# Second attention: the rotation's and k's low parts' six large operations on VectorE, and a new order of turns

## The chip, the cores and the metric

One core of a Trainium2 chip runs the whole program. The metric is the device time of one execution in microseconds (us). Three executions of the kernel before took 3129.73, 3131.2 and 3140.07 us; the median is 3131.2 us.

## The reference, cut to what matters

The program is a chain of four layers on 4 x 1024 tokens of width 128: an attention with a feed-forward part, a gated feed-forward part, a second attention, and a mixture of experts. Only the second attention is touched. Cut to its core, it computes for each of 4 batches and 16 heads of width 64 (float32):

```
q, k, v = split(rms_norm(x) @ w_qkv.T)      # S = 1024 tokens
q, k = apply_rope(q), apply_rope(k)         # t * cos + rotate_half(t) * sin
k, v = concat([pm, k]), concat([pm, v])     # 4 persistent keys ahead
attn = softmax(where(causal, q @ k.T / 8, -max))
out  = (attn @ v) @ w_out.T
```

## The kernel before, in words

**Pairs.** The function `attention1` handles two heads at a time: 4 batches x 8 pairs of heads = 32 pairs, `n` = 0 to 31. Each engine has its own instruction queue, written by hand, and the same loop over pairs (`pairs`, two pairs per turn of the loop). In the body for pair `n` the kernel works on several pairs at once: it projects and rotates q and k of pair `ahead` = n+1, computes the plain scores and the row maxima of pair `n`, computes the transposed scores, the exponentials, the sums and the product with v of pair `before` = n-1, and finishes what is left of pair `past` = n-2.

**Turns.** A body has 14 turns, `m` = 0 to 13. Tables (`SCORES_AT`, `LOW_AT`, `QK_AT`, `TURN_AT`, `SUMS_AT`, `NORM_AT`, `OUT_AT`, `STACKS_AT`) say in which turn an engine does which piece. Every engine executes its queue strictly in the order written, and semaphores join the queues.

**TensorE (PE).** In turn m < 12 it computes transposed scores of block m for both heads (`scores_t`, lines 1071 to 1080), then the pieces the tables put there: plain scores of one of six groups of query tiles of one head (`scores`, 1045 to 1052), a projection of q or k (`proj_qk`, 1017), the sums of the exponentials of one half of the queries (`sums`, 1104), an output projection (`proj_out`, 1111), and the product with v of block m-2 (`pv`, 1092, 1095). After turn 13 it projects v (`proj_v`, 1024, 1028). `max_turn` (1058) transposes the finished row maxima of a head; it waits for the last maximum of that head.

**VectorE (DVE).** It multiplies the projection by the cosine and swaps neighbours (`rotate`, 1240 and 1241), adds exponentials up (`add`, 1296), reduces the scores to maxima (`maxima`, 1255, with a small step at 1262 behind the last group), takes q's low part (`q_low`, 1246), normalises (`normalise`, 1272), adds the output (`add_out`, 1277) and copies v (`values`, 1267).

**ScalarE (ACT).** It takes the exponentials (`exps`, 1187), the logarithm and the exponential that make the reciprocals of the sums (`reciprocals`, 1200 and 1202), copies of q and k into the operands of the scores (`stacks`, 1167), and the copy of the turned maxima (`max_rows`, 1193). SyncE (SP) sends those rows on by a DMA (`row_out`, 977) into row places of q2; the first transposed scores of the next body wait for that (`m_row`).

**GpSimd (POOL).** For each pair it multiplies the swapped q and k by the sine (1351), adds the two halves (1356), copies the persistent keys (1365) and takes k's low part for both heads (1367).

**Buffers.** Two PSUM buffers `sa` go round among projections, plain scores, output projections and v; two buffers `stp` go round among transposed scores, sums and turned maxima. PE must wait with a use of `sa` until DVE has read the use two before it, and with a use of `stp` until ACT has read the use two before it.

**Order at the seam of two bodies, before.** PE: `proj_v`, `max_turn(n, 1)`; next body: transposed scores of block 0, `sums(past, 1)`, transposed scores of block 1, `proj_qk`. ACT: `max_rows(n, 1)`; next body: two stacks, the exponentials of block 0, `reciprocals(past, 1)`, a stack. DVE: `values`; next body: the q or k work, with `normalise(past, 1)` in turn 1.

Of the kernel before, what the change touches and what calls it, by code (L numbers as in the profile page):

```python
# [12 lines left out]
ALU = mybir.AluOpType  # L13
# [773 lines left out]
def attention1(nc, d, k, hT, x_tok):  # L787
# [28 lines left out]
            for h in range(2)]  # L816
# [14 lines left out]
                 8: [(1, 0)], 9: [(1, 1)], 10: [(1, 2)], 11: [(1, 3)], 12: [(1, 4)], 13: [(1, 5)]}  # L831
    LOW_AT = {1: 0, 5: 1}
    QK_AT = {1: 0, 2: 1}
    TURN_AT = 10

    SUMS_AT, NORM_AT, OUT_AT = (7, 0), (8, 1), (9, 3)
    STACKS_AT = {-1: [(0, 0), (0, 1)], 0: [(0, 2)], 1: [(0, 3)], 2: [(1, 0)], 3: [(1, 1)], 4: [(1, 2)], 5: [(1, 3)]}
# [12 lines left out]
    with ExitStack() as ctx:  # L850
# [28 lines left out]
        max_done = sem("max_done")  # L879

# [82 lines left out]
        @block.sync  # L963
        def _(sp):
            st = Ring(TURNS - 1, ST_USES)

            def load_w(n, p):
                pair, tokens = now(sp, n % NP1), now(sp, n // NP1 * S)

                wait_if(sp, ql_done, n * 2 - 2 if not isinstance(n, int) or n >= 2 else 0)  # L970
                sp.dma_start(w[p][:], d["qkv_wT"][bass.ds(pair, 1)].rearrange("o q a b -> (o q) a b")).then_inc(w_ready[p], 16)
                sp.dma_start(hb[p][:, NPM:NPM + S], hT[:, bass.ds(tokens, S)]).then_inc(w_ready[p], 16)

            def row_out(h, p):
                use, _ = st.next()
                sp.wait_ge(st_free, use + 1)
                sp.dma_start(q2[p][h][mrow(h):mrow(h) + 1, :].bitcast(F32), mt[h][:].bitcast(F32)).then_inc(m_row[h], 16)

            def body(n, p, before, ahead):
                if n is None:  # L980
                    return
                for m in range(NB):
                    if before is not None:
                        st.next(), st.next()
                    if second(before) is not None and m == SUMS_AT[1]:
                        st.next()
                    if before is not None and m == SUMS_AT[0]:
                        st.next()
                    if m == TURN_AT:
                        row_out(0, p)  # L990
                        if not (isinstance(n, int) and n + 2 >= NPAIR):
                            load_w(n + 2, p)
                row_out(1, p)

            for p in range(2):
                load_w(p, p)
            pairs(sp, body, (st,))

        @block.tensor
        def _(pe):  # L1000
# [31 lines left out]
            def scores(n, p, h, u):  # L1032

                if u == 0:
                    pe.wait_ge(stack_done, n * 8 + 4 * h + 4)
                    pe.wait_ge(ql_done, n * 2 + h + 1)
                    pe.wait_ge(pm_done, n * 4 + 2 * h + 1)
                s = sa_use()
                for i, col, with_pm in USES[u]:
                    qi = q1[p][h][:, i * P:(i + 1) * P]  # L1040
                    first = 0 if with_pm else NPM
                    keys = (i + 1) * P + NPM - first
                    for a in range(0, keys, CH):
                        b = min(a + CH, keys)
                        last = nc.tensor.matmul(s[:, col + a:col + b], qi, kHH[p][h][:, first + a:first + b], start=True, stop=(b < keys))  # L1045
                    last = nc.tensor.matmul(s[:, col + keys - P:col + keys], idb[:], maskq[:], start=False, stop=True)  # L1046
                if u == 0:
# [12 lines left out]
            def scores_t(n, p, h, m):  # L1060

                c, j, qs = span(m)
                if m == 0:
                    pe.wait_ge(kl_done, n * 2 + h + 1)
                    pe.wait_ge(m_row[h], n * 16 + 16)
# [49 lines left out]
            def body(n, p, before, ahead):  # L1115
                uses = {}
                past = second(before)
                for m in range(NB + 2):
# [3 lines left out]
                    if past is not None and m == SUMS_AT[1]:  # L1122
                        sums(past, 1)
# [7 lines left out]
                    if before is not None and m == SUMS_AT[0]:  # L1131
                        sums(before, 0)
                    if before is not None and m == OUT_AT[0]:
                        proj_out(before, 0)
                    for h in range(2):
                        if before is not None and m >= 2:
                            pv(before, 1 - p, h, m - 2, uses[m - 2, h])
                    if n is not None and m == TURN_AT:
                        max_turn(n, 0)
                if ahead is not None:  # L1140
                    proj_v(ahead, 1 - p)
                if n is not None:
                    max_turn(n, 1)
                else:
                    sums(before, 1)
                    proj_out(before, 1)
# [7 lines left out]
        def _(act):  # L1154
# [51 lines left out]
            def body(n, p, before, ahead):  # L1206
                past = second(before)
                for m in range(-1, NB):
# [3 lines left out]
                    if past is not None and m == SUMS_AT[1]:  # L1212
                        reciprocals(past, 1)
                    if before is not None and m == SUMS_AT[0]:
                        reciprocals(before, 0)
# [3 lines left out]
                    if n is not None and m == TURN_AT:  # L1219
                        max_rows(n, 0)  # L1220
                if n is not None:
                    max_rows(n, 1)
                else:
                    reciprocals(before, 1)
# [4 lines left out]
        def _(dve):  # L1229
# [7 lines left out]
            def rotate(n, t):  # L1237
                s, _ = full()
                wait_if(dve, rope_done, n * 2 + t - 1)
                nc.vector.tensor_tensor(t1[t][:], s[:], rope[:, 0, :], ALU.mult)  # L1240
                nc.vector.stream_shuffle(sh[t][:], s[:], swap).then_inc(sa_free, 1)  # L1241

            def q_low(n, p, h):
                R, O = rows(h), other(h)
                dve.wait_ge(stack_done, n * 8 + 4 * h + 1)
# [52 lines left out]
            def body(n, p, before, ahead):  # L1298
                uses = {}
                past = second(before)  # L1300
                for m in range(NB + 2):
                    if before is not None:
# [3 lines left out]
                        if past is not None and m == SUMS_AT[1]:  # L1306
                            st.next()
                        if m == SUMS_AT[0]:
# [8 lines left out]
                    if ahead is not None and m in QK_AT:  # L1317
                        rotate(ahead, QK_AT[m])
# [8 lines left out]
                    if n is not None and m == TURN_AT:  # L1327
                        st.next()
                if n is not None:
                    st.next()  # L1330
                if ahead is not None:
                    values(ahead, 1 - p)
                if n is None:
                    normalise(before, 1)
                    add_out(before, 1)

            for t in range(2):
                rotate(0, t)
# [4 lines left out]
        def _(pool):  # L1343
            sar = Ring(TURNS - 1, SA_USES)

            def turn_half(n, t):

                use, _ = sar.next()
                wait_if(pool, kl_done, n * 2)
                pool.wait_ge(sa_free, use + 1)  # L1350
                nc.gpsimd.tensor_tensor(sh[t][:], sh[t][:], rope[:, 1, :], ALU.mult).then_inc(sin_done, 1)  # L1351
                if t == 0:
                    wait_if(pool, ql_done, n * 2)
                wait_if(pool, stack_done, n * 8)
                pool.wait_ge(sin_done, n * 2 + t + 1)
                nc.gpsimd.tensor_tensor(qk32[t][:], t1[t][:], sh[t][:], ALU.add).then_inc(rope_done, 1)  # L1356

            def low_k(n, p):
                for h in range(2):
                    R = rows(h)  # L1360
                    pool.wait_ge(stack_done, n * 8 + 4 * h + 2)
                    wait_if(pool, kl_done, n * 2 + h)
                    head = n % NP1 * 2 + h
                    for part, dst in enumerate((kHH[p][h], kL1[p][h])):
                        nc.gpsimd.tensor_copy(dst[:, 0:NPM], pmp[:, bass.ds(head, 1), part, :].rearrange("q o m -> q (o m)")).then_inc(pm_done, 1)  # L1365
                    pool.wait_ge(pm_done, n * 4 + 2 * h + 2)
                    nc.gpsimd.tensor_tensor(kL1[p][h][R, NPM:NPM + S], qk32[1][R, :], kHH[p][h][R, NPM:NPM + S].bitcast(F32),
                                            ALU.subtract).then_inc(kl_done, 1)

            def body(n, p, before, ahead):  # L1370
                def skip(count):
                    for _ in range(count):
                        sar.next()

                if n is not None:
                    low_k(n, p)
                if ahead is not None:
                    for t in range(2):
                        turn_half(ahead, t)
                if n is not None:  # L1380
                    skip(2 * len(USES))
                if before is not None:
                    skip(1)
                if second(before) is not None:
                    skip(1)
                if ahead is not None:
                    skip(1)

            for t in range(2):
                turn_half(0, t)  # L1390
            sar.next()
            pairs(pool, body, (sar,))

# [357 lines left out]
```

## Time and profile before

| | |
|---|---|
| median of 3 executions | 3131.2 us |
| profiled execution, its own time | 3133.38 us |
| its span | 3131.6 us |
| second attention, about | 1005 to 2550 us of the span |
| one pair in the steady part | 47.34 to 49.85 us |

How to read it: the span is cut by engine into busy and idle time, and an idle time is put down to the instruction that ended it. A stretch of the span can be asked for alone; a pair is taken from the first matmul of `proj_v` to that of the next.
### The profile page before, as it was taken

What the parts mean: (1) busy time and instruction counts of PE and PEld (TensorE: products, weight loads), DVE (VectorE), ACT (ScalarE), POOL (GpSimd) and SP (SyncE); (2) the same over time, 40 slices, a digit from 0 to 9 for tenths busy, and PEclk for the clock granted to TensorE, in tenths of its full rate; (3) what the DMA queues carried; (4) which work ended last, traced back from release to release, by engine and by line L of the source; (5) the groups of instructions that cost most, each with busy time, mean ns of one, the idle gap of its engine ahead of it and who ended that gap; (6) DMA issues with size and microseconds to landing.
All of it is one profiled execution on the core that took longest, in us unless ns stands there. A gap on an engine that the chain in (4) does not pass through costs nothing. (4 is left out here: it accounts for less than half of the span.)

```text
span 3131.6 us, 47866 instructions
## 1 busy us (share of the span) xinstructions
PE 2703.9 (86%) x14848; PEld 1511.7 (48%) x14848; DVE 2217.7 (71%) x3850; ACT 1628.2 (52%) x2716; POOL 628.4 (20%) x607
## 2 busy tenths in 40 slices
PE   4888888887855888999989999899898997999998
PEld 2111111115533455555555555555555556888888
DVE  6999999996656777878778787787877852332222
ACT  2899999995311344444444445444444443444443
POOL 0000000003322432323323233232232300000000
PEclk7899999998888799999999999999999998999999
DMA  5311111100001000000000000000000001000000
GB/s 158 74 31 31 30 30 30 30 0 2 7 8 39 19 10 19 9 19 19 9 19 9 19 19 9 19 9 19 19 9 19 10 1 61 5 8 5 5 4 8
DMA packets 37994, 66.49 MB, mean 21 GB/s; under 512 B 4958, under 2 KB 22503, under 8 KB 37387
## 3 DMA queue, kind: packets, MB, share of 16 engines
q1 hardware_dynamic: 37898, 65.24, 7.4%
q8 instruction: 58, 0.95, 0.1%
q14 instruction: 38, 0.30, 0.0%
HBM read 37.70 MB, written 10.49 MB: 15 GB/s over the span
## 5 line engine op out<-in xcount | busy, mean ns | idle before, releaser
L357 DVE TENSOR_REDUCE s_neg_max<-s_scores 128x1 f32<-128x1024 f32 x512 | 598.9, 1214 | 42.0 <-PE s_scores L298 34.5
L382 ACT ACTIVATE s_exps<-s_scores,s_neg_max 128x1024 f32<-128x1024 f32 x512 | 568.4, 1112 | 64.7 <-DVE s_neg_max L357 62.1
L1296 DVE TENSOR_TENSOR s_exp_sum<-s_exp_sum,s_exps 128x512 f32<-128x512 f32 (+4 forms) x768 | 520.4, 721 | 18.2 <-PE s_outT L1092 15.8
L1187 ACT ACTIVATE s_exps<-s_scoresT 128x512 f32<-128x512 f32 (+3 forms) x640 | 285.6, 470 | 453.9 <-PE s_scoresT L1072 165.3
L1255 DVE TENSOR_REDUCE s_max<-s_scores 128x1 f32<-128x132 f32 (+7 forms) x512 | 371.3, 754 | 66.5 <-PE s_scores L1046 59.8
L1071 PE MATMUL s_scoresT<-s_q,s_kHH 128*128 128x512 f32 (+3 forms) x768 | 340.2, 443 | 60.3 <-DMA s_q<-s_max_rows 54.0
L298 PE MATMUL s_scores<-s_q_stack,s_k_stack 96*128 96x512 bf16 x1024 | 317.5, 397 | 85.5 <-ACT s_exps L382 49.7
L1539 ACT ACTIVATE s_hT<-s_ps_h,s_b 128x512 f32<-128x512 f32 x288 | 193.1, 688 | 226.3 <-PE s_ps_h L1472 225.4
L312 PE MATMUL s_post_acc<-s_exps,s_v_scaled 128*32 128x512 f32 x2048 | 279.8, 620 | 22.5 <-ACT post L372 21.8
L1071 PEld LDWEIGHTS s_scoresT<-s_q,s_kHH 128*128 128x128 f32 x768 | 152.5, 199 | 292.8 <-issue 203.1
L1092 PE MATMUL s_outT<-s_exps,s_v 128*64 128x512 f32 (+3 forms) x1280 | 290.8, 490 | 0.0
L1045 PE MATMUL s_scores<-s_kHH,s_q 128*128 128x512 f32 (+3 forms) x768 | 246.9, 401 | 49.1 <-DVE s_max L1255 39.9
L1626 DVE SCALAR_TENSOR_TENSOR s_acc<-s_ps_o,s_gates,s_acc 128x128 f32<-128x128 f32 x256 | 72.1, 345 | 305.9 <-PE s_ps_o L1485 305.9
L1072 PE MATMUL s_scoresT<-s_q,s_kL 128*128 128x512 f32 (+3 forms) x768 | 278.6, 363 | 0.0
L1485 PE MATMUL s_ps_o<-s_w,s_hT 128*128 128x128 f32 x2304 | 274.9, 276 | 0.0
L1485 PEld LDWEIGHTS s_ps_o<-s_w,s_hT 128*128 128x128 f32 x2304 | 268.5, 192 | 8.5
L298 PEld LDWEIGHTS s_scores<-s_q_stack,s_k_stack 96*128 96x128 bf16 x1024 | 61.5, 99 | 431.5 <-ACT s_exps L382 380.2
L1240 DVE TENSOR_TENSOR s_t_cos<-s_scores,s_rope 128x1024 f32<-128x1024 f32 x64 | 78.3, 1224 | 170.6 <-PE s_scores L1017 170.5
L1365 POOL CAST s_kHH<-s_pm_parts 128x4 fp32r (+1 forms) x64 | 12.2, 191 | 889.5 <-ACT s_kHH L1167 889.5
L1045 PEld LDWEIGHTS s_scores<-s_kHH,s_q 128*128 128x128 f32 x768 | 140.4, 204 | 104.1 <-DVE s_max L1255 53.1
L1356 POOL TENSOR_TENSOR s_qk<-s_t_cos,s_t_sin 128x1024 f32<-128x1024 f32 x64 | 162.1, 2533 | 121.2 <-DVE s_q L1246 118.4
L1351 POOL TENSOR_TENSOR s_t_sin<-s_t_sin,s_rope 128x1024 f32<-128x1024 f32 x64 | 157.8, 2466 | 31.5 <-DVE s_t_sin L1241 26.6
(195 smaller groups left out, 4195.1 us busy)
## 6 DMA issues: line engine op xcount, KB each, us to landing
s_h_batch<-hT SPq DMA_DIRECT2D x32, 512.0 KB, 3.3
s_q_stack<-q_parts SPq DMA_DIRECT2D x48, 192.0 KB
s_k_stack<-k_parts SPq DMA_DIRECT2D x48, 192.0 KB
s_w<-qkv_wT SPq DMA_DIRECT2D x32, 192.0 KB, 2.4
k_parts<-s_qk_parts SPq DMA_DIRECT2D x40, 128.0 KB, 2.4
q_parts<-s_qk_parts SPq DMA_DIRECT2D x24, 128.0 KB, 2.4
s_w<-w1T SPq DMA_DIRECT2D x1, 2304.0 KB, 8.8
s_w<-w2T SPq DMA_DIRECT2D x1, 2304.0 KB
```

Source lines behind the costliest of these rows:

```text
L298: last = nc.tensor.matmul(ps[n % RING][:, half * CH:(half + 1) * CH], ks[p][:, h, (u % QG) * P:(u % QG + 1) * P], qs[p][:, h, half * CH:(h ...
L312: last = nc.tensor.matmul(po[32 * h:32 * h + 32, half * CH:(half + 1) * CH], vz[:, u % RING, h, :], e[:, u % RING, h, half * CH:(half + 1) ...
L357: nc.vector.tensor_reduce(nm[:, u % RING, h:h + 1], ps[n % RING][:], AX, ALU.max, negate=True).then_inc(max_ready, 1)
L382: nc.scalar.activation(e[:, u % RING, h, :], ps[n % RING][:], ACT.Exp, bias=nm[:, u % RING, h:h + 1], accum_out=den[:, u % RING, h:h + 1]) ...
L1045: last = nc.tensor.matmul(s[:, col + a:col + b], qi, kHH[p][h][:, first + a:first + b], start=True, stop=(b < keys))
L1071: nc.tensor.matmul(s[:, 0:n_q], kHH[p][h][:, keys], q1[p][h][:, at], start=True, stop=False)
L1072: last = nc.tensor.matmul(s[:, 0:n_q], kL1[p][h][:, keys], q2[p][h][:, at], start=False, stop=not diag)
L1092: last = nc.tensor.matmul(po[c][rows(h), qs], v[p][:, j, h, :], e_of[:, 0:n_q], start=(j == 0), stop=not tail, skip_group_check=True)
L1187: nc.scalar.activation(out[:, 0:n_q], stp[r][:, 0:n_q], ACT.Exp, scale=SCALE).then_inc(st_free, 1)
L1255: last = nc.vector.tensor_reduce(dst, src, AX, ALU.max)
L1296: nc.vector.tensor_tensor(esum[h][c][:, to], esum[h][c][:, to], e[h][RANK[m] % EB][:, of], ALU.add).then_inc(add_done, 1)
L1485: last = nc.tensor.matmul(ps_o[r][:, t, :], hT[r][:, f, tok], w2[:, e, f, :], start=(e > 0 and f == 0), stop=(f == NF - 1))
```

## The change

- The four multiplications by the sine and sums of the rotation (2 x 128x1024 each per pair) and k's low part of both heads (2 x 64x1024) move from POOL's queue to DVE's: `k_low` in turns 2 and 3, `sine` in turns 5 and 6, `roped` in turns 7 and 13. POOL keeps the four small copies of the persistent keys.
- Plain scores: head 1's groups 1 and 2 both in turn 9, the later ones one turn earlier (the last in turn 12). q's low parts in turns 0 and 6 in place of 1 and 5.
- `max_turn(n, 1)` stands in turn 13 ahead of that turn's `pv`, no longer behind `proj_v`.
- `sums(before, 1)` stands behind `proj_v` at the end of the body, no longer in turn 0 of the next one; on ACT `reciprocals(before, 1)` follows `max_rows(n, 1)`, ahead of the next body's two stacks and exponentials. `normalise` and `add_out` of that half move to turns 0 and 2, those of the other half to turns 9 and 11; `sums(before, 0)` stays in turn 7.
- The order of the stacks changes.

```diff
     SCORES_AT = {3: [(0, 0)], 4: [(0, 1), (0, 2)], 5: [(0, 3)], 6: [(0, 4)], 7: [(0, 5)],
-                 8: [(1, 0)], 9: [(1, 1)], 10: [(1, 2)], 11: [(1, 3)], 12: [(1, 4)], 13: [(1, 5)]}
-    LOW_AT = {1: 0, 5: 1}
+                 8: [(1, 0)], 9: [(1, 1), (1, 2)], 10: [(1, 3)], 11: [(1, 4)], 12: [(1, 5)]}
+    LOW_AT = {0: 0, 6: 1}
     QK_AT = {1: 0, 2: 1}
-    TURN_AT = 10
-    SUMS_AT, NORM_AT, OUT_AT = (7, 0), (8, 1), (9, 3)
-    STACKS_AT = {-1: [(0, 0), (0, 1)], 0: [(0, 2)], 1: [(0, 3)], 2: [(1, 0)], 3: [(1, 1)], 4: [(1, 2)], 5: [(1, 3)]}
+    TURN_AT = (10, 13)
+    SUMS_AT, NORM_AT, OUT_AT = 7, (9, 0), (11, 2)
+    STACKS_AT = {-1: [(0, 0), (0, 1)], 0: [(1, 1)], 1: [(0, 2)], 2: [(1, 0)], 3: [(1, 2)], 4: [(0, 3)], 5: [(1, 3)]}
+    STACK_NO = {piece: k + 1 for k, piece in enumerate(x for m in sorted(STACKS_AT) for x in STACKS_AT[m])}
+    SIN_AT, ROPE_AT, KLOW_AT = (5, 6), (7, 13), (2, 3)
...
# TensorE, body
-                    if past is not None and m == SUMS_AT[1]:
-                        sums(past, 1)
...
+                    if n is not None and m in TURN_AT:
+                        max_turn(n, TURN_AT.index(m))
                     for h in range(2):
                         if before is not None and m >= 2:
                             pv(before, 1 - p, h, m - 2, uses[m - 2, h])
-                    if n is not None and m == TURN_AT:
-                        max_turn(n, 0)
                 if ahead is not None:
                     proj_v(ahead, 1 - p)
-                if n is not None:
-                    max_turn(n, 1)
-                else:
+                if before is not None:
                     sums(before, 1)
+                if n is None:
                     proj_out(before, 1)
...
# ScalarE, body
                 if n is not None:
                     max_rows(n, 1)
-                else:
+                if before is not None:
                     reciprocals(before, 1)
...
# VectorE
+            def sine(n, t, use):
+                dve.wait_ge(sa_free, use + 1)
+                nc.vector.tensor_tensor(sh[t][:], sh[t][:], rope[:, 1, :], ALU.mult).then_inc(sin_done, 1)
+
+            def roped(n, t):
+                dve.wait_ge(sin_done, n * 2 + t + 1)
+                wait_if(dve, stack_done, n * 8)
+                nc.vector.tensor_tensor(qk32[t][:], t1[t][:], sh[t][:], ALU.add).then_inc(rope_done, 1)
+
+            def k_low(n, p, h):
+                R = rows(h)
+                dve.wait_ge(stack_done, n * 8 + STACK_NO[h, 1])
+                nc.vector.tensor_tensor(kL1[p][h][R, NPM:NPM + S], qk32[1][R, :], kHH[p][h][R, NPM:NPM + S].bitcast(F32),
+                                        ALU.subtract).then_inc(kl_done, 1)
...
# GpSimd
-                nc.gpsimd.tensor_tensor(sh[t][:], sh[t][:], rope[:, 1, :], ALU.mult).then_inc(sin_done, 1)
...
-                nc.gpsimd.tensor_tensor(qk32[t][:], t1[t][:], sh[t][:], ALU.add).then_inc(rope_done, 1)
...
-                    nc.gpsimd.tensor_tensor(kL1[p][h][R, NPM:NPM + S], qk32[1][R, :], kHH[p][h][R, NPM:NPM + S].bitcast(F32),
-                                            ALU.subtract).then_inc(kl_done, 1)
```

## Rows read from the trace of the kernel before

**Rows 1.** The page, busy time of each engine over the whole span

```profile
PE 2703.9 (86%) x14848; PEld 1511.7 (48%) x14848; DVE 2217.7 (71%) x3850; ACT 1628.2 (52%) x2716; POOL 628.4 (20%) x607
```

**Rows 2.** Stretches of four pairs: length, each engine's busy us (instructions), PEclk, DMA, GB/s

```profile
1585.90:1633.24 47.34, 42.66 (x231) 24.24 (x230) 38.71 (x59) 21.96 (x38) 15.58 (x10) 1.00 0.04 15
1633.24:1681.90 48.66, 44.05 (x232) 25.28 (x230) 38.92 (x59) 21.98 (x38) 15.14 (x10) 0.96 0.04 15
1681.90:1730.45 48.55, 44.06 (x232) 24.99 (x230) 38.70 (x59) 22.18 (x38) 15.58 (x10) 0.96 0.04 15
1730.45:1780.30 49.85, 45.43 (x232) 25.47 (x230) 38.78 (x59) 21.98 (x38) 15.12 (x10) 0.93 0.04 15
```

**Rows 3.** Waits from 1095.2 to 2459.8 (28 pairs): us in total, times, longest

```profile
PE s_scores L1111 <- DVE s_oT L1272: 39.4, 28, 1.5
...
PE s_scores L1045 <- DVE s_max L1255: 34.7, 28, 1.3
```

**Rows 4.** DVE's groups by shape, same 28 pairs: busy us, mean ns | idle before

```profile
L1296 DVE TENSOR_TENSOR s_exp_sum<-s_exp_sum,s_exps 128x512 f32<-128x512 f32 x224 | 235.8, 1092 | 6.2 <-PE s_outT L1092 5.1
L1296 DVE TENSOR_TENSOR s_exp_sum<-s_exp_sum,s_exps 128x260 f32<-128x260 f32 x112 | 134.7, 1243 | 0.0
L1241 DVE STREAM_SHUFFLE s_t_sin<-s_scores 128x1024 f32<-128x1024 f32 x56 | 73.5, 1312 | 0.0
...
L1240 DVE TENSOR_TENSOR s_t_cos<-s_scores,s_rope 128x1024 f32<-128x1024 f32 x56 | 68.6, 1225 | 152.6 <-PE s_scores L1017 152.6
L1246 DVE TENSOR_TENSOR s_q<-s_qk,s_q 64x1024 fp32r<-64x1024 f32 x56 | 68.3, 1220 | 8.1 <-ACT s_q L1167 6.6
...
L1262 DVE TENSOR_TENSOR s_max<-s_max,s_pm_max 128x2 f32<-128x2 f32 x56 | 20.1, 359 | 1.9
```

**Rows 5.** DVE in order of time, no POOL operation beside it: start us, us

```profile
1522.54 1.28 DVE L1296 TENSOR_TENSOR s_exp_sum<-s_exp_sum,s_exps 128x512 f32<-128x512 f32 x2
...
1533.06 0.76 DVE L1296 TENSOR_TENSOR s_exp_sum<-s_exp_sum,s_exps 128x260 f32<-128x260 f32 x2
...
1535.37 1.23 DVE L1255 TENSOR_REDUCE s_max<-s_scores 128x1 f32<-128x1024 f32 x1
1536.63 0.16 DVE L1262 TENSOR_TENSOR s_max<-s_max,s_pm_max 128x2 f32<-128x2 f32 x1
```

**Rows 6.** PE in order of time, three stretches: start us, us

```profile
1517.75 1.08 PE L1104 MATMUL s_scoresT<-s_exp_sum,s_ones 128*64 128x512 f32 x4
...
1533.56 0.66 PE L1092 MATMUL s_outT<-s_exps,s_v 128*64 128x260 f32 x4
1534.14 0.73 PE L1045 MATMUL s_scores<-s_kHH,s_q 128*128 128x512 f32 x2
...
1588.35 0.27 PE L1058 MATMUL s_scoresT<-ident,s_max 128*8 128x128 f32 x1
...
1590.95 0.49 PE L1071 MATMUL s_scoresT<-s_q,s_kHH 128*128 128x512 f32 x1 [1.80 <-DMA s_q<-s_max_rows]
...
1594.17 1.94 PE L1017 MATMUL s_scores<-s_h_batch,s_w 128*128 128x512 f32 x4
```

**Rows 7.** ACT in order of time, the seam of two bodies, and reciprocals in turn 7

```profile
1490.27 0.27 ACT L1193 ACTIVATE s_max_rows<-s_scoresT 8x128 fp32r<-8x128 f32 x1 [6.74 <-PE s_scoresT L1058]
1490.86 1.06 ACT L1167 ACTIVATE s_q<-s_qk 64x1024 fp32r<-64x1024 f32 x1 [0.32 <-issue]
1491.82 1.04 ACT L1167 ACTIVATE s_kHH<-s_qk 64x1024 fp32r<-64x1024 f32 x1
1492.77 1.24 ACT L1187 ACTIVATE s_exp_sum<-s_scoresT 128x512 f32<-128x512 f32 x2
...
1518.87 0.60 ACT L1200 ACTIVATE s_recip<-s_scoresT 128x512 f32<-128x512 f32 x1 [0.78 <-PE s_scoresT L1104]
1519.50 0.63 ACT L1202 ACTIVATE s_recip<-s_recip 128x512 f32<-128x512 f32 x1
```

**Rows 8.** POOL's last rotation operation ahead of the first pair

```profile
1019.19 3.21 POOL L1356 TENSOR_TENSOR s_qk<-s_t_cos,s_t_sin 128x1024 f32<-128x1024 f32 x1
```

More of the change, by code:

```diff
@@ L984, in body @@
                         st.next(), st.next()
-                    if second(before) is not None and m == SUMS_AT[1]:
+                    if before is not None and m == SUMS_AT:
                         st.next()
-                    if before is not None and m == SUMS_AT[0]:
-                        st.next()
-                    if m == TURN_AT:
+                    if m == TURN_AT[0]:
                         row_out(0, p)
@@ L993, in body @@
                 row_out(1, p)
+                if before is not None:
+                    st.next()
             for p in range(2):
@@ L1034, in scores @@
                 if u == 0:
-                    pe.wait_ge(stack_done, n * 8 + 4 * h + 4)
+                    pe.wait_ge(stack_done, n * 8 + max(STACK_NO[h, part] for part in range(3)))
                     pe.wait_ge(ql_done, n * 2 + h + 1)
@@ L1063, in scores_t @@
                 if m == 0:
+                    pe.wait_ge(stack_done, n * 8 + 8)
+                    pe.wait_ge(pm_done, n * 4 + 2 * h + 2)
                     pe.wait_ge(kl_done, n * 2 + h + 1)
@@ L1130, in body @@
                         proj_out(past, 1)
-                    if before is not None and m == SUMS_AT[0]:
+                    if before is not None and m == SUMS_AT:
                         sums(before, 0)
@@ L1206, in body @@
             def body(n, p, before, ahead):
-                past = second(before)
                 for m in range(-1, NB):
@@ L1211, in body @@
                             exps(before, h, m)
-                    if past is not None and m == SUMS_AT[1]:
-                        reciprocals(past, 1)
-                    if before is not None and m == SUMS_AT[0]:
+                    if before is not None and m == SUMS_AT:
                         reciprocals(before, 0)
@@ L1218, in body @@
                             stacks(n, p, h, part)
-                    if n is not None and m == TURN_AT:
+                    if n is not None and m == TURN_AT[0]:
                         max_rows(n, 0)
@@ L1222, in body @@
                     max_rows(n, 1)
-                else:
+                if before is not None:
                     reciprocals(before, 1)
@@ L1237, in rotate @@
             def rotate(n, t):
-                s, _ = full()
-                wait_if(dve, rope_done, n * 2 + t - 1)
+                s, use = full()
                 nc.vector.tensor_tensor(t1[t][:], s[:], rope[:, 0, :], ALU.mult)
                 nc.vector.stream_shuffle(sh[t][:], s[:], swap).then_inc(sa_free, 1)
+                return use
+            def sine(n, t, use):
[10 more added lines that the diff above has]
+                                        ALU.subtract).then_inc(kl_done, 1)
             def q_low(n, p, h):
                 R, O = rows(h), other(h)
-                dve.wait_ge(stack_done, n * 8 + 4 * h + 1)
+                dve.wait_ge(stack_done, n * 8 + STACK_NO[h, 0])
                 nc.vector.tensor_tensor(q1[p][h][O, :], qk32[0][R, :], q1[p][h][R, :].bitcast(F32),
@@ L1298, in body @@
             def body(n, p, before, ahead):
-                uses = {}
+                uses, turned = {}, {}
                 past = second(before)
@@ L1305, in body @@
                                 uses[m, h] = st.next()[0]
-                        if past is not None and m == SUMS_AT[1]:
-                            st.next()
-                        if m == SUMS_AT[0]:
+                        if m == SUMS_AT:
                             st.next()
@@ L1317, in body @@
                     if ahead is not None and m in QK_AT:
-                        rotate(ahead, QK_AT[m])
+                        turned[QK_AT[m]] = rotate(ahead, QK_AT[m])
+                    if n is not None and m in KLOW_AT:
+                        k_low(n, p, KLOW_AT.index(m))
+                    if ahead is not None and m in SIN_AT:
+                        sine(ahead, SIN_AT.index(m), turned[SIN_AT.index(m)])
+                    if ahead is not None and m in ROPE_AT:
+                        roped(ahead, ROPE_AT.index(m))
                     if past is not None and m == NORM_AT[1]:
@@ L1326, in body @@
                         add_out(before, 0)
-                    if n is not None and m == TURN_AT:
+                    if n is not None and m in TURN_AT:
                         st.next()
-                if n is not None:
-                    st.next()
                 if ahead is not None:
                     values(ahead, 1 - p)
+                if before is not None:
+                    st.next()
                 if n is None:
@@ L1335, in body @@
                     add_out(before, 1)
+            turned = [rotate(0, t) for t in range(2)]
             for t in range(2):
-                rotate(0, t)
+                sine(0, t, turned[t])
+            for t in range(2):
+                roped(0, t)
             values(0, 0)
@@ L1343, in _, with persistent @@
         def _(pool):
[L1344 to L1350, printed above, removed]
-                nc.gpsimd.tensor_tensor(sh[t][:], sh[t][:], rope[:, 1, :], ALU.mult).then_inc(sin_done, 1)
[L1352 to L1355, printed above, removed]
-                nc.gpsimd.tensor_tensor(qk32[t][:], t1[t][:], sh[t][:], ALU.add).then_inc(rope_done, 1)
-            def low_k(n, p):
+            def persistent(n, p):
                 for h in range(2):
-                    R = rows(h)
-                    pool.wait_ge(stack_done, n * 8 + 4 * h + 2)
-                    wait_if(pool, kl_done, n * 2 + h)
+                    pool.wait_ge(stack_done, n * 8 + STACK_NO[h, 1])
                     head = n % NP1 * 2 + h
@@ L1365, in low_k @@
                         nc.gpsimd.tensor_copy(dst[:, 0:NPM], pmp[:, bass.ds(head, 1), part, :].rearrange("q o m -> q (o m)")).then_inc(pm_done, 1)
-                    pool.wait_ge(pm_done, n * 4 + 2 * h + 2)
-                    nc.gpsimd.tensor_tensor(kL1[p][h][R, NPM:NPM + S], qk32[1][R, :], kHH[p][h][R, NPM:NPM + S].bitcast(F32),
-                                            ALU.subtract).then_inc(kl_done, 1)
             def body(n, p, before, ahead):
-                def skip(count):
-                    for _ in range(count):
-                        sar.next()
                 if n is not None:
[L1376 to L1392, printed above, removed]
+                    persistent(n, p)
+            pairs(pool, body)
 def moe(nc, d, k, x_tok, out):
```

## The prediction, made before the changed kernel was run

> **What bounds the kernel now.** The page comes first: PE is busy in 86% of the span, DVE in 71%, POOL in 20% [rows 1]. These are means over four layers, and the change touches one. So next come stretches that hold one pair each [rows 2]: the four repeat in this order through the steady part, and their mean is (47.34 + 48.66 + 48.55 + 49.85) / 4 = 48.60 us. Their busy times hardly differ; the granted clock does. The pair at a PEclk of 1.00 takes 47.34 us, the two at 0.96 take 1.2 to 1.3 us more, the one at 0.93 takes 2.5 us more. So a stretch at 1.2 GHz costs about 1.2 us, and there is one per pair on average. I call 47.34 the quiet pair and count such stretches apart.
>
> In the quiet pair DVE is busy 38.7 of 47.3 us and idle 8.6. PE's waits in the turns are two, 28 times in 28 pairs [rows 3]: for a maximum that frees a score buffer, 34.7 / 28 = 1.24 us, and for the normalised output, 39.4 / 28 = 1.41 us. Both are waits for DVE being late. A third is at the seam of two bodies: the second head's first scores wait 1.80 us for the DMA of the turned maxima [rows 6].
>
> Why is DVE late? Its adds by shape [rows 4] take 1.09 us (512 wide) and 1.24 us (260 wide): the narrower is the slower. Where POOL has nothing running, two 512-wide ones take 1.28 us together and two 260-wide ones 0.76 [rows 5], so about 0.68 and 0.42 each. The difference is time in which DVE is held up while POOL runs its large operations. Per pair that is 8 x (1.09 - 0.68) + 4 x (1.24 - 0.42) + 2 x (0.36 - 0.16) [rows 4, 5] = 3.3 + 3.3 + 0.4 = 7.0 us.
>
> **The change, part by part, per pair.**
>
> *Six operations move to DVE.* q's low part is the same shape and kind as k's: 1.22 us; 128x1024 with one operand in PSUM takes 1.225 [rows 4]. Of these the next one overlaps about 0.08, so I count 1.14: 6 x 1.14 = 6.8 us. No row has the 128x1024 operation with both operands in SBUF. Below: 1.14, as nothing in the rows is quicker at this length; above: 1.31, DVE's longest of that size, with 0.1 for a wait, 6 x 1.41 = 8.5 us. The low end is nearer, since the low part has the same operands.
>
> *Adds get short again.* 7.0 us come back, as POOL keeps only its copies. So DVE's busy time per pair stays at 38.7 + 6.8 - 7.0 = 38.5 us, at other places. POOL's 15 us [rows 2] fall to under 1 us, off every path.
>
> *The two waits on DVE go*, -1.24 and -1.41, since the held-up adds stood ahead of both. What is late next? I walked both queues from the second projection's end to the last group of scores. DVE must do 29.8 us there (rotation, two low parts of k, adds, maxima, one sum, both sines, normalise, add_out, at the lengths above and 1.00 to 1.23 for the long maxima). PE has 30.1: the quiet pair's turns without its waits and without the last products. They run neck and neck. PE comes to wait at two places, 0.1 us in turn 4 and 0.3 us in turn 9, where two groups of scores now stand together: +0.4. Anything that DVE takes beyond this is paid in full.
>
> *The turned maxima of head 1 move ahead of the last product.* PE then reaches them with only one product (0.58 us, from 1533.56 to 1534.14 [rows 6]) behind the last scores, while DVE needs about 0.3 us to see the scores, 1.23 for the maximum, 0.16 for the small step [rows 5] and 0.1 back to PE: 1.8 - 0.6 = +1.2 us of waiting. Queued behind it on PE are the product, `proj_v` and the sums. In return the DMA starts some 5 us ahead of its use and the 1.80 us wait for it is gone; SP's queue has nothing else there.
>
> *The sums of the second half move to the body's end.* In the quiet pair the seam from the end of `proj_v` (the turned maxima at 1588.35) to the next projection (1594.17) takes 5.82 us, DMA wait included [rows 6]. After, ACT meets in order: logarithm, exponential, two stacks, the exponentials of block 0; and PE's scores of block 1 need a buffer that those exponentials free. From the first matmul of the sums: the logarithm starts at 1.12 (1517.75 to 1518.87 [rows 6, 7]), the exponential 0.63 later, the stacks at 2.40, then 0.96 and 0.95 each, exponentials of block 0 at 4.31 [rows 7]. The first ends at 4.9, PE starts block 1 at 5.0, its second head at 5.5 and the projection at 6.0. So the DMA wait is exchanged for a wait on ACT of about 2.6 us without a break, and the seam takes 6.03 - 5.82 = +0.2 us. The range for this: if the two stacks were hidden, 1.9 us less; if the exponentials also wait for something on DVE, as much again as its `q_low`, 1.2 us more. I take 0.2: every piece has its row.
>
> *Other reorderings* (stacks, q's low parts, outputs a turn or two later): the stacks are done two turns or more ahead of their readers, hidden by PE's projections at 1.9 us each [rows 6]. Without that cover a stack would cost 1.05 us [rows 7]. Taken as 0.
>
> *Ahead of the first pair* POOL's chain of four operations ended at 1022.4 [rows 8]; on DVE it would end some 3.5 us earlier. I take -2.5 once, between 0 and -3.6.
>
> *Clock.* The quiet pair becomes 47.34 - 2.65 + 0.4 + 1.2 + 0.2 = 46.5 us. The row with the DMA wait shows PE standing idle at each seam, and such seams are where the clock falls in part of the pairs. After, there is an idle time of 2.6 us in its place, and one of 1.2 us amid small matmuls. I take one stretch at 1.2 GHz per pair as before, between none and two or three: 46.5 + 1.2 = 47.7 us.
>
> **Sum.** 48.6 - 47.7 = 0.9 us over 30 full pairs = 27, and 2.5 at the start: 29.5 us. The profiled execution's own time is 3133.4 us, so 3103.9; it stands 2.2 above the median of the runs shown, so 3102 us against that median.
>
> **A rule that speaks against it.** DVE's share in the quiet pair is 38.71 / 47.34 = 82%, that of weight loads 24.24 / 47.34 = 51% [rows 2]. The Trainium skill (Perfetto Trace Analysis, "Identifying the Most-Contended Engine") takes the engine of the highest occupancy for the one to relieve, and judges TensorE by weight loads; by that DVE is the bound and this change loads it. Its section "Optimizing Scalar/DVE Operations" adds that GpSimd and DVE share a read port, so that offloading between those two might not help; with that the trace agrees (1.24 us against 0.42). By the first rule alone the sum would be that of rival 4.
>
> **Rivals.**
>
> 1. *The clock stays up.* If PE's idle times fall so that none is followed by 1.2 GHz, a pair takes 46.5: (48.6 - 46.5) x 30 + 2.5 = 65.5 us, 3066 us. For it: a quiet pair exists already [rows 2]. Against: the idle time at the seam gets longer. 0.13.
>
> 2. *The clock falls more often; this one ends slower.* The place is the pair's end: 1.2 us idle in turn 13 and 2.6 us at the seam, each followed by 1.2 GHz, one of them perhaps twice. Two to three stretches give 46.5 + 2.4 = 48.9 to 46.5 + 3.6 = 50.1 us: 30 x 0.3 - 2.5 to 30 x 1.5 - 2.5, that is 3138 to 3174 us. It decides from about 1.8 stretches per pair on. For it: a pair with two exists [rows 2]. Against: two of the present idle times in the turns are gone. 0.18.
>
> 3. *DVE's queue is the bound.* With the upper price, 8.5 in place of 6.8 us, PE waits for up to 1.7 us more, and 0.9 is lost: 0 to 0.8 us slower at worst, with half of it about 3130 us. For it: 29.8 beside 30.1 us leaves no slack. Against: the row of q's low part. 0.16.
>
> 4. *The adds stay long*, because something other than POOL holds them. Then DVE is busy 38.7 + 6.8 = 45.5 us and, with its 8.6 us of idle time, a pair takes 54: 30 x 5.5 = 165, about 3295 us. Against: rows 5. 0.03.
>
> My forecast has 0.50, with a range of its own from 3085 to 3120 us (0.6 us per pair either way).
>
> **Numbers.** A measurement of this kernel can tell 0.3%, 9.4 us, from no change. Faster by more: 0.50 + 0.13 = 0.63; within: rival 3, 0.16; slower: rivals 2 and 4, 0.21. The range from 3064 to 3148 us holds rival 1, rival 3 and the lower part of rival 2; left out are the rest of rival 2, rival 4 and a better start than I count.
>
> **What would show it.** Adds at 0.68 and 0.42 us in DVE's groups, and moved operations at 1.22. No wait of PE for the normalised output; a wait of 1.2 us ahead of the second head's turned maxima; none for the DMA; 2.6 us idle ahead of block 1 for exponentials of block 0. A quiet pair of 46.5 us, PEclk per pair 0.96. I am wrong if DVE shows long waits of PE for maxima, if the seam takes more than 7 us, or if PEclk falls below 0.94.

## The result, and the profile after

| | before | after |
|---|---|---|
| median | 3130.5 us (4 runs) | 3106.5 us (4 runs, 3103.4 to 3106.7) |
| ratio | | 0.9919, 95% interval 0.9903 to 0.9936 |
| span of the profiled execution | 3131.6 us | 3104.3 us |
| a pair in the steady part | 48.6 us in the mean | 47.8 us, nearly every one |

The changed kernel is 0.8% faster, 24 us; 3102 us was forecast, 29 us less than before. The stretches of two pairs, in the columns of [rows 2] (length, busy us of PE, weight loads, DVE, ACT, POOL, then PEclk, DMA, GB/s):

```profile
1759.46:1807.26 47.80, 43.89 (x232) 25.76 (x230) 39.17 (x65) 22.02 (x38) 0.62 (x4) 0.96 0.04 15
1807.27:1855.05 47.78, 43.97 (x232) 25.67 (x230) 39.16 (x65) 22.01 (x38) 0.62 (x4) 0.96 0.04 15
```

POOL fell from 15 us to 0.6, and DVE, with six large operations more, is as busy as it was: 39.2 us beside 38.7 [rows 2]. DVE's groups by shape say why; the same groups before are in [rows 4]:

```profile
L1311 DVE TENSOR_TENSOR s_exp_sum<-s_exp_sum,s_exps 128x512 f32<-128x512 f32 x225 | 144.3, 682 | 0.0
...
L1245 DVE TENSOR_TENSOR s_t_sin<-s_t_sin,s_rope 128x1024 f32<-128x1024 f32 x58 | 70.8, 1220 | 0.9
...
L1255 DVE TENSOR_TENSOR s_kL<-s_qk,s_kHH 64x1024 fp32r<-64x1024 f32 x58 | 70.3, 1212 | 0.9
L1250 DVE TENSOR_TENSOR s_qk<-s_t_cos,s_t_sin 128x1024 f32<-128x1024 f32 x56 | 68.6, 1225 | 1.7
...
L1311 DVE TENSOR_TENSOR s_exp_sum<-s_exp_sum,s_exps 128x260 f32<-128x260 f32 x114 | 43.6, 423 | 0.9
...
L1277 DVE TENSOR_TENSOR s_max<-s_max,s_pm_max 128x2 f32<-128x2 f32 x56 | 9.1, 163 | 1.9
```

The adds take 0.68 and 0.42 us where they took 1.09 and 1.24, and the moved operations 1.21 to 1.23. What PE waits for, in the stretch 1095 to 2459 (us in total, times, longest); the same view before is in [rows 3]:

```profile
PE s_scoresT L1077 <- ACT s_exp_sum L1190: 64.4, 29, 2.3
...
PE s_scoresT L1062 <- DVE s_max L1277: 28.5, 28, 1.0
...
PE s_scores L1049 <- DVE s_pm_max L1270: 12.5, 28, 0.5
```

The waits for the normalised output and for the DMA are gone. In their place stand one on ACT at the seam (64.4 / 29 = 2.2 us), one ahead of the turned maxima (1.02 us) and one in turn 9 (0.45 us). PE in order of time over the end of a body and the seam, where [rows 6] show the same instructions before:

```profile
1804.25 0.66 PE L1098 MATMUL s_outT<-s_exps,s_v 128*64 128x260 f32 x4
1805.92 0.27 PE L1062 MATMUL s_scoresT<-ident,s_max 128*8 128x128 f32 x1 [1.02 <-DVE s_max L1277]
...
1808.10 3.36 PE L1028 MATMUL s_scores<-s_w,s_h_batch 128*128 128x128 f32 x14
1811.39 1.10 PE L1110 MATMUL s_scoresT<-s_exp_sum,s_ones 128*64 128x512 f32 x4
...
1816.23 0.44 PE L1077 MATMUL s_scoresT<-s_q,s_kHH 128*128 128x388 f32 x1 [2.23 <-ACT s_exp_sum L1190]
...
1817.23 1.94 PE L1021 MATMUL s_scores<-s_h_batch,s_w 128*128 128x512 f32 x4
```

Fourteen matmuls of v's projection take 3.36 us here; at full clock they take 1.83 (see the stacks' experiment below). The one stretch at 1.2 GHz of each pair lies there, behind the wait for the maxima, and costs 1.5 us. What ACT does at the seam, against [rows 7]:

```profile
1812.54 0.60 ACT L1203 ACTIVATE s_recip<-s_scoresT 128x512 f32<-128x512 f32 x1 [6.05 <-PE s_scoresT L1110]
1813.17 0.63 ACT L1205 ACTIVATE s_recip<-s_recip 128x512 f32<-128x512 f32 x1
1813.71 1.04 ACT L1170 ACTIVATE s_q<-s_qk 64x1024 fp32r<-64x1024 f32 x1
1814.66 1.04 ACT L1170 ACTIVATE s_kHH<-s_qk 64x1024 fp32r<-64x1024 f32 x1
1815.60 1.05 ACT L1190 ACTIVATE s_exp_sum<-s_scoresT 128x512 f32<-128x512 f32 x2
```

ACT stands idle for 6 us, then does five things in a row; PE waits for the fifth, the exponentials of block 0, which free a buffer.

### The profile page after: what moved, and what is told of

It reads as the page before. It is cut to its first block and busy times, and to the rows that moved or that the text cites. A ratio compares the mean times of both kernels' runs of the same rounds, so it can differ in the third digit from the quotient of the medians.

```text
span 3104.3 us, 47784 instructions
## 1 busy us (share of the span) xinstructions
PE 2697.0 (87%) x14848; PEld 1530.4 (49%) x14848; DVE 2237.8 (72%) x4042; ACT 1627.2 (52%) x2716; POOL 159.3 (5%) x415
## 5 line engine op out<-in xcount | busy, mean ns | idle before, releaser
L1077 PE MATMUL s_scoresT<-s_q,s_kHH 128*128 128x512 f32 (+3 forms) x768 | 332.0, 432 | 68.3 <-ACT s_exp_sum L1190 67.1
L1311 DVE TENSOR_TENSOR s_exp_sum<-s_exp_sum,s_exps 128x512 f32<-128x512 f32 (+4 forms) x768 | 322.5, 463 | 9.9 <-PE s_outT L1098 6.6
L1078 PE MATMUL s_scoresT<-s_q,s_kL 128*128 128x512 f32 (+3 forms) x768 | 267.7, 349 | 0.0
L1049 PE MATMUL s_scores<-s_kHH,s_q 128*128 128x512 f32 (+3 forms) x768 | 238.0, 389 | 19.9 <-DVE s_pm_max L1270 16.2
L1078 PEld LDWEIGHTS s_scoresT<-s_q,s_kL 128*128 128x128 f32 x768 | 146.5, 191 | 13.2 <-issue 7.2
L1021 PE MATMUL s_scores<-s_h_batch,s_w 128*128 128x512 f32 x256 | 128.4, 626 | 26.5 <-DMA s_h_batch<-hT 22.8
L1203 ACT ACTIVATE s_recip<-s_scoresT 128x512 f32<-128x512 f32 x64 | 38.2, 598 | 212.5 <-PE s_scoresT L1110 212.5
L1170 ACT ACTIVATE s_q<-s_qk 64x1024 fp32r<-64x1024 f32 x128 | 134.6, 1051 | 17.1 <-DVE s_qk L1250 14.7
```

Of the source, the lines that this page charges most:

```text
L1077: nc.tensor.matmul(s[:, 0:n_q], kHH[p][h][:, keys], q1[p][h][:, at], start=True, stop=False)
L1078: last = nc.tensor.matmul(s[:, 0:n_q], kL1[p][h][:, keys], q2[p][h][:, at], start=False, stop=not diag)
L1311: nc.vector.tensor_tensor(esum[h][c][:, to], esum[h][c][:, to], e[h][RANK[m] % EB][:, of], ALU.add).then_inc(add_done, 1)
```

## The experiments

The theory: POOL's large operations held up DVE's adds; with them gone, what a pair takes is PE's work plus PE's own waits, and each wait has one place in the written order. The rivals: the new order brings the gain (A); or DVE's queue is the bound, whatever the order (B). Lengths of a pair are taken from the start of one projection of v to the next. Each ratio is to the kernel before, run beside it on the same chip (medians 3128.7, 3123.0 and 3127.1 us in the three groups).

**The move alone.** In the kernel before, with nothing of its order changed:

```diff
+    SIN_AT, ROPE_AT, KLOW_AT = (6, 7), (8, 13), (2, 5)
...
+                    if n is not None and m in KLOW_AT:
+                        k_low(n, p, KLOW_AT.index(m))
...
```

> The order of turns, sums and stacks of before; only the six large operations move from GpSimd to VectorE (k's low parts in turns 2 and 5, sines in 6 and 7, the sums of the halves in 8 and 13). Theory (VectorE was held up by GpSimd's operations; TensorE's order decides the rest): the 512-wide and 260-wide adds take 0.68 and 0.42 us, the two waits of TensorE on VectorE of 1.24 and 1.41 us go, the 1.80 us wait for the DMA stays, no wait of 1.0 us ahead of the turned maxima. A pair takes about 47.34 - 2.65 + 0.2 + 1.2 (one stretch at 1.2 GHz) = 46.1 us, 3055 us in all, faster than the changed kernel. Rival A (the new order brings the gain): no gain, about 3130 us. Rival B (VectorE's queue is the bound): 3106 us or more.

Measured: 3070.0 us (3055.8 to 3083.5), ratio 0.9802 (0.9751 to 0.9852): faster than the changed kernel's 0.9919. Two executions took 3056 and 3058 us and two 3081 and 3083, at a granted clock of 0.955 and 0.945 over the span; the trace is of the longest. PE's waits from 1500 to 2000, 11 pairs:

```profile
PE s_scoresT L1074 <- DMA s_q<-s_max_rows: 19.9, 11, 1.8
PE s_scores L1114 <- DVE s_oT L1290: 15.6, 11, 1.4
```

The adds are short (682 and 417 ns) and the wait for a maximum is gone, but the wait for the normalised output stayed at 1.41 us. In that kernel the sum of q's halves (1.21 us) stands in turn 8 ahead of the normalising; whether it or the turns themselves make the wait is asked below.

```profile
1502.90 1.21 DVE L1253 TENSOR_TENSOR s_qk<-s_t_cos,s_t_sin 128x1024 f32<-128x1024 f32 x1
1504.04 0.68 DVE L1290 TENSOR_TENSOR s_oT<-s_outT,s_recip 128x512 f32<-128x512 f32 x1
...
1505.00 1.15 PE L1114 MATMUL s_scores<-s_out_w,s_oT 128*128 x8 [1.41 <-DVE s_oT L1290]
```

**The order alone.** The changed kernel with the six operations left to POOL's queue.

> The order of the changed kernel, with the six large operations left on GpSimd. Theory: adds stay at 1.09 and 1.24 us, TensorE still waits for VectorE in the turns, and the wait of about 1 us ahead of the turned maxima comes on top: a pair of about 47.34 + 1.2 + 0.2 + 1.2 = 49.9 us, 3170 us in all. Rival A (the new order brings the gain): adds at about 1.1 us and still about 3106 us.

Measured: 3161.9 us, ratio 1.0122 (1.0086 to 1.0159): slower than before. The size came out (50.0 us a pair beside 49.9), but its make-up only in part, so that is luck. The 512-wide adds are still held up, the 260-wide ones are not, as other work now lies beside POOL's operations; PE's waits for maxima are 0.8 us a pair. The rest is the clock, which falls more often: pairs take 48 to 49 us or 51 us, at a PEclk of 0.96 to 0.93 or 0.90, where one stretch per pair had been counted.

```profile
L1297 DVE TENSOR_TENSOR s_exp_sum<-s_exp_sum,s_exps 128x512 f32<-128x512 f32 x80 | 81.0, 1050 | 0.3
...
L1297 DVE TENSOR_TENSOR s_exp_sum<-s_exp_sum,s_exps 128x260 f32<-128x260 f32 x42 | 15.9, 420 | 0.0
```

The two parts multiply to the whole: 0.9802 x 1.0122 = 0.992. The move gains 2%, the new order gives more than half of it back. Rival A falls. (The split is near, not exact: the move alone has the six operations in partly other turns than the changed kernel.)

**POOL busy beside DVE.** The changed kernel, and on POOL:

```diff
+                if ahead is not None:
+                    for i in range(4):
+                        wait_if(pool, spare_done, n * 4 + i)
+                        nc.gpsimd.tensor_tensor(spare[:], rope[:, 0, :], rope[:, 1, :], ALU.mult).then_inc(spare_done, 1)
```

> The changed kernel, and for each pair four multiplications of 128x1024 on GpSimd into a tile that nobody reads, 2.4 us each, waited for by nobody. Theory (large GpSimd operations hold up VectorE's operations with two SBUF operands): such VectorE operations beside them grow to 1.1 us and more, VectorE's busy time per pair grows by 4 to 8 us, and as there is no slack in its queue the kernel takes 3170 to 3290 us. Rival (what made the adds long was their place or the data they waited for): adds stay at 0.68 and 0.42 us, 3106 us.

Measured: 3208.3 us, one run; a pair takes 51.2 us. POOL's operations (2.52 us) fall beside DVE's turns 1 to 3, and DVE's operations there get long: in the mean k's low part goes from 1.21 to 1.98 us, the 388-wide adds from 0.55 to 0.83. The means mix two cases, as the timeline of one pair shows: the low part beside POOL takes 2.52 us, the one behind POOL's last operation 1.22. The 512-wide adds, with nothing of POOL beside them, stay.

```profile
L1313 DVE TENSOR_TENSOR s_exp_sum<-s_exp_sum,s_exps 128x512 f32<-128x512 f32 x72 | 46.2, 681 | 0.0
L1257 DVE TENSOR_TENSOR s_kL<-s_qk,s_kHH 64x1024 fp32r<-64x1024 f32 x20 | 39.6, 1979 | 0.3
L1313 DVE TENSOR_TENSOR s_exp_sum<-s_exp_sum,s_exps 128x388 f32<-128x388 f32 x40 | 31.5, 826 | 0.0
L1242 DVE STREAM_SHUFFLE s_t_sin<-s_scores 128x1024 f32<-128x1024 f32 x20 | 26.3, 1317 | 0.0
L1241 DVE TENSOR_TENSOR s_t_cos<-s_scores,s_rope 128x1024 f32<-128x1024 f32 x20 | 24.5, 1224 | 29.8 <-PE s_scores L1023 29.8
```

```profile
1619.32 10.58 POOL L1381 TENSOR_TENSOR s_spare<-s_rope 128x1024 f32<-128x1024 f32 x4
...
1622.80 1.22 DVE L1241 TENSOR_TENSOR s_t_cos<-s_scores,s_rope 128x1024 f32<-128x1024 f32 x1
...
1625.16 2.52 DVE L1257 TENSOR_TENSOR s_kL<-s_qk,s_kHH 64x1024 fp32r<-64x1024 f32 x1
...
1628.20 2.60 DVE L1313 TENSOR_TENSOR s_exp_sum<-s_exp_sum,s_exps 128x388 f32<-128x388 f32 x2
...
1631.91 1.22 DVE L1257 TENSOR_TENSOR s_kL<-s_qk,s_kHH 64x1024 fp32r<-64x1024 f32 x1
```

DVE's busy time grew by 2 x 0.77 + 4 x 0.28 = 2.7 us a pair, less than the 4 to 8 expected, yet the pair by 3.4: PE waits for maxima (22 us in 10 pairs) and PEclk falls to 0.93. The cause is shown: nobody waits for POOL here, and DVE's operations with two SBUF operands still get longer. The shuffle and the product with the cosine, which read PSUM, do not (1.32 and 1.22 us), though they lie beside POOL too and the product reads the same tile as POOL. The Trainium skill (GPSIMD Engine Reference, "Specifications") says that POOL shares its SBUF interfaces with DVE and contends with DVE instructions that have two SBUF inputs; these rows agree.

**The seam.** The next pair's two stacks ahead of the reciprocals, in the changed kernel's ScalarE queue:

```diff
                 if n is not None:
                     max_rows(n, 1)
+                if ahead is not None:
+                    for h, part in STACKS_AT[-1]:
+                        stacks(ahead, 1 - p, h, part)
                 if before is not None:
                     reciprocals(before, 1)
```

> The changed kernel, with the two stacks of the next pair (2 x 0.95 us on ScalarE) issued ahead of the reciprocals of the second half, where ScalarE waits for the sums anyway. Theory (the seam is bound by ScalarE's chain of logarithm, exponential, two stacks, exponentials of block 0): TensorE's wait ahead of block 1 falls from 2.23 us to about 0.3, a pair from 47.8 to 45.9 us, 3106 - 57 = 3049 us. Rival B (VectorE's queue is the bound): the wait moves into the turns and the time stays within 10 us of 3106.

Measured: 2997.8 us, ratio 0.9584 (0.9554 to 0.9615), against 0.9919 without it. Every pair takes 44.34 us: 3.46 less, 1.9 for the wait as expected and 1.5 because the clock no longer falls.

```profile
1529.60:1573.94 44.34, 42.33 (x233) 24.29 (x231) 39.16 (x65) 22.13 (x38) 0.61 (x4) 1.00 0.05 16
```

```profile
1572.59 0.27 PE L1062 MATMUL s_scoresT<-ident,s_max 128*8 128x128 f32 x1 [1.02 <-DVE s_max L1282]
...
1574.77 1.83 PE L1028 MATMUL s_scores<-s_w,s_h_batch 128*128 128x128 f32 x14
...
1579.45 0.44 PE L1077 MATMUL s_scoresT<-s_q,s_kHH 128*128 128x388 f32 x1 [0.34 <-ACT s_exp_sum L1190]
```

The same wait of 1.02 us stands ahead of the same projection, now at full clock. DVE is busy for the same 39.2 us of a shorter pair: rival B falls for the changed kernel.

**The turned maxima.** In the changed kernel, behind the last product:

```diff
-                    if n is not None and m in TURN_AT:
-                        max_turn(n, TURN_AT.index(m))
+                    if n is not None and m == TURN_AT[0]:
+                        max_turn(n, 0)
                     for h in range(2):
                         if before is not None and m >= 2:
                             pv(before, 1 - p, h, m - 2, uses[m - 2, h])
+                    if n is not None and m == TURN_AT[1]:
+                        max_turn(n, 1)
```

> The changed kernel, with the turned maxima of head 1 behind the last product of turn 13 and not ahead of it. Theory (the 1.02 us wait ahead of them is TensorE's own, and the stretch at 1.2 GHz in the projection of v follows it): the product covers the wait, a pair loses 1.0 us and the stretch leaves the projection of v; the 2.2 us of idle time at the seam stays, so the clock may fall there instead: 46.3 - 1.0 + 1.2 = 46.5 us a pair, about 3067 us, or 45.3 and 3031 us if it does not fall. Rival (the wait only moves to the DMA of the turned maxima, which then comes late): no gain, 3106 us.

Measured: 3040.8 us (3027.5 to 3044.1), ratio 0.9739 (0.9724 to 0.9754), between the two cases written down. No wait for the DMA appears, so the rival falls. In the profiled execution, the shortest of the five, pairs take 44.99 or 46.67 us, 45.6 in the mean: the clock falls in about every third pair. The wait at the seam stays in all of them, and where the clock falls, it does so behind that wait, in a projection that takes 1.94 us otherwise:

```profile
PE s_scoresT L1077 <- ACT s_exp_sum L1192: 24.6, 11, 2.2
```

```profile
1501.03 0.45 PE L1077 MATMUL s_scoresT<-s_q,s_kHH 128*128 128x388 f32 x1 [2.23 <-ACT s_exp_sum L1192]
...
1502.04 3.44 PE L1021 MATMUL s_scores<-s_h_batch,s_w 128*128 128x512 f32 x4
```

**Both.**

> The changed kernel with both: the two stacks ahead of the reciprocals, and the turned maxima behind the last product. Theory: 44.34 - 1.0 = 43.3 us a pair, about 2967 us, granted clock 1.00 in the pairs. Rival (VectorE's queue is the bound at 39.2 us busy of 44.3): a wait of the same length appears in the turns, 2998 us.

Measured: 2954.3 us (2951.2 to 2955.4), ratio 0.9457 (0.9444 to 0.9470): the best version, 5.4% faster than before and 4.7% faster than the changed kernel by their ratios. Every pair takes 43.11 us at full clock, 1.23 less than with the stacks alone, and no new wait of 1 us appears:

```profile
1515.42:1558.53 43.11, 42.08 (x232) 24.39 (x231) 39.15 (x66) 22.17 (x38) 0.62 (x4) 1.00 0.04 17
```

```profile
PE s_scores L1049 <- DVE s_pm_max L1277: 5.3, 12, 0.5
PE s_scoresT L1077 <- ACT s_exp_sum L1192: 4.1, 12, 0.3
PE s_scores L1117 <- DVE s_t_sin L1247: 1.4, 6, 0.2
```

**How much slack DVE has.** One more multiplication on DVE per pair, in the kernel with the stacks first, in turn 8:

```diff
+                    if ahead is not None and m == 8:
+                        nc.vector.tensor_tensor(spare[:], rope[:, 0, :], rope[:, 1, :], ALU.mult)
```

> The kernel with the two stacks ahead of the reciprocals (2998 us), and one more multiplication of 128x1024 on VectorE per pair (1.14 us, its result read by nobody) in turn 8, ahead of the wait of 0.4 us of TensorE in turn 9. Theory (no slack in VectorE's queue in the turns): paid nearly in full, 1.0 to 1.2 us a pair, 3028 to 3036 us. Rival (TensorE alone is the bound): under 0.4 us a pair, below 3010 us.

Measured: 3050.3 us, ratio 0.9758 (0.9741 to 0.9774). Pairs take 45.32 or 46.92 us: without a stretch at 1.2 GHz 0.98 us more than 44.34, as expected; but the clock falls in about every other pair, so that the sum, 52 us between the medians, is above the expected 30 to 38.

The same operation (1.21 us) in turn 0:

> The same, with that one more multiplication in turn 0, where VectorE stands idle for 2.5 us until the projection. Theory (slack there): free, 2996 to 3001 us. Rival (VectorE's busy time per pair is what binds): 1.1 us a pair as in turn 8, about 3032 us.

Measured: 3002.5 us, ratio 0.9611 (0.9596 to 0.9625). Pairs take 44.34 us as without it, but for three (45.9 to 47.4 us) where PEclk fell; those make most of the difference to 2998, and why the clock fell in those was not found. The same 1.2 us are free at the seam and paid in the turns: it is the place in DVE's queue that counts, not its busy share of 88%.

**The wait for the normalised output.** In the kernel with only the move:

```diff
-    SIN_AT, ROPE_AT, KLOW_AT = (6, 7), (8, 13), (2, 5)
+    SIN_AT, ROPE_AT, KLOW_AT = (6, 7), (9, 13), (2, 5)
```

> The kernel with only the move (3070 us), whose TensorE still waits 1.41 us for the normalised output; the sum of q's halves, which stands in turn 8 ahead of the normalising (1.14 us), goes to turn 9. Theory (that wait came from work standing ahead of the normalising on VectorE: the held-up adds before, this sum after the move): the wait falls from 1.41 to about 0.3 us, a quiet pair from 45.98 to 44.9 us, 30 to 35 us less in all, about 3037 us. Rival (the wait comes from the turns 8 and 9 themselves, which stand too close): it stays at 1.2 to 1.4 us and the time stays at 3060 to 3080 us.

Measured: 3033.5 us, ratio 0.9703 (0.9686 to 0.9720). The wait fell to 0.28 us, a pair without a stretch at 1.2 GHz to 44.9 us:

```profile
PE s_scoresT L1074 <- DMA s_q<-s_max_rows: 19.8, 11, 1.8
PE s_scores L1114 <- DVE s_oT L1290: 3.1, 11, 0.3
```

And with the later turns of the changed kernel for the first half's output:

```diff
-    SUMS_AT, NORM_AT, OUT_AT = (7, 0), (8, 1), (9, 3)
+    SUMS_AT, NORM_AT, OUT_AT = (7, 0), (9, 1), (11, 3)
```

> The kernel with only the move; normalising and output of the first half go from turns 8 and 9 to turns 9 and 11, as in the changed kernel, and the sum of q's halves stays in turn 8. Both theories: the wait for the normalised output goes, a quiet pair falls from 45.98 to 44.6 us, about 3028 us. It tells apart whether a wait of TensorE for a maximum takes its place: then above 3050 us.

Measured: 3014.5 us, ratio 0.9642 (0.9625 to 0.9659). The wait is gone and none for a maximum took its place; pairs take 44.5 us (44.4 and 44.6 in turn), some 45.8. The time is 14 us below the expected 3028, as a stretch at 1.2 GHz follows in few pairs only. So this wait comes from work ahead of the normalising on DVE, and the later turns absorb 1.4 us of it. This is a piece of the changed kernel's order that gains 1.6% (0.9642 beside 0.9802), so, if the pieces add up, the rest of that order costs about 2.9% (0.9919 / 0.9642); the two waits mended above are in that rest.

## Why the prediction was right, and which of its steps were off

- **The adds get short, and six operations at 1.22 us take their place.** Right in both sizes. The cause was argued from rows then; the move alone and POOL's operations that nobody waits for show it.
- **The two waits on DVE go.** They went. That held-up adds stood ahead of both was the right kind of cause; for the normalised output, though, any work of that length will do it, as the sum of q's halves did. There the changed kernel is safe through its later turns, which the prediction had taken as worth nothing: with the move alone the wait stayed at 1.41 us. That this term came out is luck.
- **The two queues run neck and neck.** Right: +0.4 forecast in turns 4 and 9, 0.45 us found in turn 9 and about 0.1 at an output projection. With the stacks first, an operation added in turn 8 is paid with 0.98 of its 1.2 us.
- **The turned maxima: +1.2 us.** 1.02 measured. The piece was right and a little too large.
- **The seam: 6.03 us** from the sums to the next projection. 5.84 measured (1811.39 to 1817.23), with the five pieces on ACT in the order written down. The prediction named the two stacks as worth 1.9 us if hidden, and did not ask how; moving them ahead of the reciprocals gained the 3.4%.
- **The clock: one stretch per pair.** Right in number, wrong in place and size. It was put at the seam, at 1.2 us; it lies in the projection of v, behind the wait for the maxima, and costs 1.5 us. That a quiet pair (47.8 - 1.5 = 46.3, forecast 46.5) came out slightly shorter made up for it. The number itself was taken over from the kernel before, not worked out, and pairs in these runs have a PEclk from 1.00 (stacks first) to 0.90 (the order alone): luck again, since each such stretch is worth more than the whole change of 0.8 us a pair.
- **The start: -2.5 us.** From the first projection to the first pair of the steady part 3.1 us were gained, near the forecast, but not by the piece that was priced. The chain did end 3.6 us sooner (12.9 us behind the first projection's start, beside 16.5). By the second projection of v nothing of it was left (41.1 us beside 38.4), as PE's waits for DVE in the first body grew from 3.7 to 11.6 us; the body behind it then took 45.0 us beside 50.9. Over the same two bodies the order alone, with the chain still on POOL, gained 6.7 us and the move alone 2.6; what makes these gains stays open. In the two profiled executions 3.2 us more lie ahead of the second attention and 2.2 us were lost behind it, both in layers that the change does not touch and that differ by up to 9 us among the traces. The 29 steady pairs gave 29 x 0.82 = 23.7 us.
- **By the most-contended engine** the change should have cost time: the Trainium skill (Perfetto Trace Analysis, "Identifying the Most-Contended Engine") would have relieved DVE at 82%. It was loaded, and the kernel got faster, since what POOL took from DVE (7.0 us a pair) was as much as POOL did for it (2 x (1.22 + 1.23 + 1.21) = 7.3 us on DVE). In the version with both mends DVE is busy 39.15 / 43.11 = 91%, and PE waits for it 0.6 us a pair.

What the prediction did not see is that its small sum hides two large ones: -2.0% for the move and +1.2% for the order.

## What to carry to other kernels

Compare an engine's operation alone with the same operation beside another engine's work before calling that work hidden: POOL's 15 us a pair cost DVE 7. When one change does two things, run each alone; here one was taking back more than half of the other's gain. And at the seam of two loop bodies, read each in-order queue for what could have been done while it stood idle: two stacks moved across 6 us of ACT's idle time gave 3.4%, more than the change itself.

## What was not expected of the hardware

The clock's answer to idle time is not read off one wait. In the changed kernel the 1.02 us wait ahead of the turned maxima is followed by 1.2 GHz in nearly every pair; with the later wait of 2.2 us at the seam gone, the same 1.02 us wait is followed by full clock in every pair. With the 2.2 us wait alone, the same in every pair, the clock falls in about every third pair of the profiled execution. So a wait's price was its own length plus up to 1.7 us that came and went with another wait (46.67 beside 44.99 us a pair). Which combination the clock answers to stays open.
